# Two attentions and two feed-forwards in one program: key scales by one product with a matrix of means, scores shifted and masked in one VectorE operation, f32 down products, and other orders of loads and splits

## What was changed

In second attention, the means of the squared keys come from one f32 product with a 128x128 matrix of 1/128, so that they stand already repeated on all partitions, and ScalarE takes ln and then exp(-0.5 x) of them; the same pair replaces square root and reciprocal for the layer norm and the query norms, under one table. The query tables are negated, so scores come out negated: one DVE instruction adds the negated mask (it was a bf16 product with the identity), multiplies by the query's scale, writes the result to SBUF and takes the minimum, which is the exponential's bias; the exponential reads SBUF. Score banks are free for the next group once that instruction is done. Group 1's queries are turned on POOL instead of DVE, from ScalarE's copies.

In the second feed-forward the down product and the last product take f32 operands as they are; their weights are no longer split, and what they multiply isn't either. POOL splits WG in two parts, three pieces of seven during first feed-forward and four ahead of the keys of second attention.

At the start, the inputs and weights of first attention and of the context products are laid out so that a partition reads one contiguous stretch of rows (x transposed with a stride to match); the bias load is issued later; a fill of Qt's padding rows runs after the masks on DVE instead of ahead of the first statistics; the addition of the bias to x goes behind the rank picks and three weight splits on POOL.

The diff without declarations of tiles and semaphores, the lists of split pieces, and dropped calls of functions that are gone (shift, high halves of hs). `split_late` now goes through the pieces of WB and WDA alone.

```diff
@@ -185,7 +182,7 @@
...
         dst = words_f32(p.weight[n])
-        src = p.a[n].rearrange("(k p) n -> p k n", p=P)
+        src = p.a[n].rearrange("(p k) n -> p k n" if n in ("WKC", "WVC") else "(k p) n -> p k n", p=P)
...
@@ -290,10 +287,10 @@
...
                 sp.dma_start(p.X[:, 0, :], x[:, 0, :]).then_inc(s_x, 16)
-                sp.dma_start(wk[:, :, :], a["wk0T"].rearrange("(k p) n -> p k n", p=P)).then_inc(s_wk, 16)
+                sp.dma_start(wk[:, :, :], a["wk0T"].rearrange("(p k) n -> p k n", p=P)).then_inc(s_wk, 16)
...
                 sp.dma_start(mask_i[:, :], a["mask_tok"]).then_inc(s_m, 16)
-                sp.dma_start(wv[:, :, :], a["wv0T"].rearrange("(k p) n -> p k n", p=P)).then_inc(s_wv, 16)
+                sp.dma_start(wv[:, :, :], a["wv0T"].rearrange("(p k) n -> p k n", p=P)).then_inc(s_wv, 16)
...
@@ -305,7 +302,9 @@
...
                     sp.dma_start(Qt[rows, G0:2 * G0, :], parked[x].rearrange("(g r) n -> r g n", g=G0)).then_inc(p.loaded["queries"], 16)
-                load_weights(p, sp, "WVC WK WQ")
+                load_weights(p, sp, "WVC")
+                sp.dma_start(bo[:, :], a["bo0"].broadcast_to([P, D])).then_inc(s_bo, 16)
+                load_weights(p, sp, "WK WQ")
...
@@ -349,34 +348,36 @@
...
                 g.memset(p.mean128[:, :], 1.0 / HD1).then_inc(s_eng, 1)
-                g.dma_start(p.mask1[:, :], a["mask1"]).then_inc(p.loaded["mask"], 16)
+                g.memset(p.mask1[:, 0:T1], 0.0)
+                g.dma_start(p.mask1[:, T1:T1 + S], a["mask1"]).then_inc(p.loaded["mask"], 16)
...
                 g.tensor_tensor(p.CTS[:, 1, :, :], CT[:, :, :], p.CTS[:, 0, :, :], ALU.subtract).then_inc(s_cts, 1)
+                rank_picks(p, g, s_picks)
+                split_weights(p, g, "WKC WVC WK")
...
                 g.tensor_tensor(p.X[:, :, :], p.X[:, :, :], bo[:, :].rearrange("p (o d) -> p o d", o=1).broadcast_to([P, TB, D]), ALU.add).then_inc(s_xb, 1)
-                rank_picks(p, g, s_picks)
-                split_weights(p, g, "WKC WVC WK")
...
                     g.tensor_scalar(w, w, p.inv[:, 2:3], MAGIC, ALU.mult, ALU.add).then_inc(s_pass, 1)
+                g.wait_ge(p.loaded["mask"], 16)
+                g.tensor_scalar(p.mask1[:, T1:T1 + S], p.mask1[:, T1:T1 + S], -1.0, None, ALU.mult).then_inc(s_xb, 1)
...
                 act.dma_start(p.X[:, 1, :], a["x"].rearrange("(t p) d -> p t d", p=P)[:, 1, :]).then_inc(s_x1, 16)
-                act.dma_start(CT[:, :, :], a["ctxT"].rearrange("(k p) n -> p k n", p=P)).then_inc(s_ct, 16)
-                act.dma_start(wq[:, :, :], a["wq0T"].rearrange("(k p) n -> p k n", p=P)).then_inc(s_wq, 16)
+                act.dma_start(CT[:, :, :], a["ctxT"].rearrange("(p k) n -> p k n", p=P)).then_inc(s_ct, 16)
+                act.dma_start(wq[:, :, :], a["wq0T"].rearrange("(p k) n -> p k n", p=P)).then_inc(s_wq, 16)
...
                 bring_table(act, ACT.Ln)
-                act.dma_start(bo[:, :], a["bo0"].broadcast_to([P, D])).then_inc(s_bo, 16)
...
@@ -465,10 +466,6 @@
...
                 ch = Chain(v, s_dch)
-                v.wait_ge(s_warm, 1)
-                v.wait_ge(s_fixb, 2)
-                v.tensor_scalar(Qt[ROW_M:ROWS, G0:2 * G0, :].rearrange("p (a b) n -> p a (b n)", b=2), p.warm[ROW_M:ROWS, :].rearrange("p (o n) -> p o n", o=1).broadcast_to([ROWS - ROW_M, G0 // 2, 512]),
-                                fix[ROW_M:ROWS, 0:1], None, ALU.add).then_inc(s_fix, 1)
...
@@ -486,6 +483,10 @@
...
                 v.tensor_scalar(valid[:, :], mask_i[:, :], 0.0, None, ALU.not_equal).then_inc(s_valid, 1)
+                v.wait_ge(s_warm, 1)
+                v.wait_ge(s_fixb, 2)
+                v.tensor_scalar(Qt[ROW_M:ROWS, G0:2 * G0, :].rearrange("p (a b) n -> p a (b n)", b=2), p.warm[ROW_M:ROWS, :].rearrange("p (o n) -> p o n", o=1).broadcast_to([ROWS - ROW_M, G0 // 2, 512]),
+                                fix[ROW_M:ROWS, 0:1], None, ALU.add).then_inc(s_fix, 1)
...
@@ -582,7 +583,7 @@
...
                     for t in range(TB):
-                        mm = pe.transpose(bank[2][:, k * S + t * P:k * S + (t + 1) * P], p.xn[:, t, k * P:(k + 1) * P], p.identf[:, :])
+                        mm = pe.transpose(bank[2][:, k * S + t * P:k * S + (t + 1) * P], p.xn[:, t, k:D:KD], p.identf[:, :])
...
@@ -812,6 +813,7 @@
...
                 split_weights(p, g, "WA")
+                split_weights(p, g, "WG", slice(0, WG_FIRST))
...
@@ -1089,6 +1092,7 @@
...
                 split_weights(p, g, "WV")
+                split_weights(p, g, "WG", slice(WG_FIRST, None))
...
@@ -1097,24 +1101,25 @@
...
                 def turn_queries(u):
-                    late = Chain(g, s_late, 3 * (u - 2))
-                    g.wait_ge(s_xq, u - 1)
+                    late = Chain(g, s_late, 3 * (u - 1))
+                    g.wait_ge(s_xq, u)
                     for i, table in enumerate((CQ, SQ2)):
-                        late.add(g.tensor_tensor(four(QX[:, u - 2, i, :]), four(QX[:, u - 2, i, :]), over(table, 4), ALU.mult))
+                        late.add(g.tensor_tensor(four(QX[:, u - 1, i, :]), four(QX[:, u - 1, i, :]), over(table, 4), ALU.mult))
                     late.wait()
-                    late.link(g.tensor_tensor(words_f32(QT[:, REP1 * u:REP1 * u + REP1, :, :]), four(QX[:, u - 2, 0, :]), four(QX[:, u - 2, 1, :]), ALU.add))
+                    late.link(g.tensor_tensor(words_f32(QT[:, REP1 * u:REP1 * u + REP1, :, :]), four(QX[:, u - 1, 0, :]), four(QX[:, u - 1, 1, :]), ALU.add))
...
                 queries(0)
-                queries(1)
-                turn_queries(2)
-                turn_queries(3)
-                split_weights(p, g, "WG")
-                split_late(p, g, slice(0, IN_ATTENTION))
+                for u in range(1, KV1):
+                    turn_queries(u)
+                split_late(p, g, slice(0, None))
...
             def _(act):
-                norm_roots(p, act, s_var, s_sd)
+                act.wait_ge(s_var, 1)
+                act.activation(p.ln_rs[:, 0, :], p.ln_mv[:, :, 1], ACT.Ln, bias=p.eps[:, 0:1]).then_inc(s_sd, 1)
+                act.wait_ge(s_sd, 1)
+                act.activation(p.ln_rs[:, 1, :], p.ln_rs[:, 0, :], ACT.Exp, scale=-0.5).then_inc(s_sd, 1)
...
@@ -1127,18 +1132,30 @@
...
+                def key_scales(cc):
+                    act.wait_ge(s_kms, cc + 1)
+                    act.activation(krep(cc), bank[cc][:, :], ACT.Ln, bias=p.eps[:, 2:3]).then_inc(s_krms, 1)
+                    act.wait_ge(s_krms, cc + 1)
+                    act.activation(krep(cc), krep(cc), ACT.Exp, scale=-0.5).then_inc(s_krep, 1)
+
+                def turned_by_halves(u):
+                    act.activation(QX[:, u - 1, 0, :], Qb(u)[:, :], ACT.Copy)
+                    act.activation(QX[0:HD1 // 2, u - 1, 1, :], Qb(u)[HD1 // 2:HD1, :], ACT.Copy)
+                    act.activation(QX[HD1 // 2:HD1, u - 1, 1, :], Qb(u)[0:HD1 // 2, :], ACT.Copy).then_inc(s_xq, 1)
+
                 squares(0)
-                act.wait_ge(s_kms, 1)
-                act.activation(p.krms[:, 0, :], bank[0][:, 0:2 * KV1], ACT.Sqrt, bias=p.eps[:, 2:3]).then_inc(s_krms, 1)
-                for u in range(1, KV1):
-                    squares(u)
-                    if u >= 2:
-                        act.activation(QX[:, u - 2, 0, :], Qb(u)[:, :], ACT.Copy)
-                        act.activation(QX[0:HD1 // 2, u - 2, 1, :], Qb(u)[HD1 // 2:HD1, :], ACT.Copy)
-                        act.activation(QX[HD1 // 2:HD1, u - 2, 1, :], Qb(u)[0:HD1 // 2, :], ACT.Copy).then_inc(s_xq, 1)
+                key_scales(0)
+                squares(1)
+                key_scales(1)
+                turned_by_halves(1)
+                squares(2)
+                turned_by_halves(2)
+                squares(3)
                 act.wait_ge(s_qss, KV1)
-                act.activation(rq[:, 0, :], bank[2][:, 0:H1], ACT.Sqrt, bias=p.eps[:, 1:2]).then_inc(s_qrms, 1)
-                bring_table(act, ACT.Exp)
+                act.activation(rq[:, 0, :], bank[2][:, 0:H1], ACT.Ln, bias=p.eps[:, 1:2]).then_inc(s_qrms, 1)
+                act.wait_ge(s_qrms, 1)
+                act.activation(rq[:, 1, :], rq[:, 0, :], ACT.Exp, scale=-0.5).then_inc(s_rq, 1)
+                turned_by_halves(3)
...
@@ -1146,8 +1163,8 @@
...
                     act.wait_ge(s_nb, REP1 * u + h + 1)
-                    act.activation(E[:, u % 2, h, :], Sb(h)[:, :], ACT.Exp, bias=bias[:, u % 2, h:h + 1],
-                                   scale=rq[:, 1, REP1 * u + h:REP1 * u + h + 1], accum_out=sm[:, u % 2, h:h + 1]).then_inc(s_e, 1)
+                    act.activation(E[:, u % 2, h, :], E[:, u % 2, h, :], ACT.Exp, bias=bias[:, u % 2, h:h + 1], scale=-1.0,
+                                   accum_out=sm[:, u % 2, h:h + 1]).then_inc(s_e, 1)
...
@@ -1196,13 +1213,14 @@
...
                 ch = Chain(v, s_dch)
-                norm_means(p, v, ch, s_var, s_sd)
+                norm_variances(p, v, ch, s_var)
+                v.wait_ge(s_sd, 2)
...
```

(110 more changed lines are left out.)

## The program it belongs to

```python
x = x + L0_xattn(layernorm(x), ctx, ctx, mask)     # 32 heads of 8, 8 groups, causal, out projection with bias
x = x + L0_ffn(layernorm(x))                       # 8-bit activations, ternary weights, 256 -> 704 -> 256
x = x + L1_xattn(layernorm(x), ctx)
x = x + L1_ffn(layernorm(x))

def L1_xattn(x, h_ctx_kv):                         # 16 query heads of 128, 4 key heads
    q, k, v = x @ wq, x @ wk, x @ wv
    q, k = rms_norm(q, q_norm_w), rms_norm(k, k_norm_w)          # x * rsqrt(mean(x^2) + eps) * w
    k_ctx, v_ctx = rms_norm(h_ctx_kv @ wk_ctx, k_norm_w), h_ctx_kv @ wv_ctx
    q, k = q * cos + rotate_half(q) * sin, k * cos + rotate_half(k) * sin
    scores = q @ concat(k_ctx, k).T / sqrt(128) + concat(0, causal)   # 256 context keys, 256 own keys
    return softmax(scores) @ concat(v_ctx, v) @ wo

def L1_ffn(x):                                     # 8 experts of rank 64, two chosen by conf * wealth
    for e in range(8):
        g = x @ base_gate + x @ gate_A[e] @ gate_B[e] * 0.25
        u = x @ base_up + x @ up_A[e] @ up_B[e] * 0.25
        h = silu(g) * u
        out += weight[e] * (h @ base_down + h @ down_A[e] @ down_B[e] * 0.25)
```

## The kernel as it stood

| | us |
|---|---|
| measured, median of three (188.76 to 190.26) | 190.0 |
| the profiled execution's own time | 190.65 |
| its span, slowest core | 188.8 |
| spans of the eight cores | 184.9 to 188.8 |
| busy PE / DVE / ACT / POOL | 174.0 / 129.1 / 96.8 / 94.1 |
| second attention starts / ends (barrier) | 74.2 / 138.2 |
| transposes of group 0, 1, 2, 3 begin | 102.2, 110.2, 119.9, 129.1 |
| largest value of a head's scores (DVE, 128x512 f32 from PSUM), sixteen of them, each | 0.69 |
| POOL turns group 2's queries and splits them, from / to | 94.2 / 99.5 |
| POOL's last split before the barrier ends | 137.5 |

### Its profile

The page is one execution under the profiler, slowest core; times in us unless marked ns, Lnnn a source line. Parts: engine busy times, 40 slices in busy tenths (PEclk is TensorE's granted clock), DMA queues, the critical chain, the costliest instruction groups (busy, mean ns, idle before and its releaser), DMA issues. The chain is left out here.

```text
span 188.8 us, 3675 instructions; the slowest of 8 cores (184.9 to 188.8 us)
## 1 busy us (share of the span) xinstructions
PE 174.0 (92%) x1389; PEld 125.5 (66%) x1389; DVE 129.1 (68%) x298; ACT 96.8 (51%) x197; POOL 94.1 (50%) x127
## 2 busy tenths in 40 slices
PE   7579999999998998999999999989979999999993
PEld 2267666566567644699846555749838898888862
DVE  6725777888968997499796979462058716666762
ACT  2208899445646535536589487573433742232220
POOL 8903951999500824401799999999950000000000
PEclk9969999999999999999999999999999999999999
DMA  5649938999998000799990000000000000000000
GB/s 148 70 90 250 313 81 234 268 280 311 313 276 326 28 0 0 208 298 285 304 352 33 0 0 0 3 0 0 0 2 3 0 3 0 3 0 2 3 0 28
DMA packets 13061, 21.32 MB, mean 113 GB/s; under 512 B 1907, under 2 KB 8948, under 8 KB 12788
## 3 DMA queue, kind: packets, MB, share of 16 engines
q1 hardware_dynamic: 11814, 20.20, 35.8%
q10 hardware_dynamic: 942, 0.79, 2.4%
q0 software_dynamic: 288, 0.10, 0.5%
HBM read 20.85 MB, written 0.33 MB: 112 GB/s over the span
## 5 line engine op out<-in xcount | busy, mean ns | idle before, releaser
L1727 PE MATMUL d<-zm,WB 128*128 128x256 bf16 x168 | 19.3, 272 | 0.3 <-DVE zm L1603 0.3
L510 DVE TENSOR_REDUCE NM<-pair 128x2 bf16<-128x512 f32 (+1 forms) x24 | 16.0, 687 | 4.4 <-PE pair L650 2.1
L1727 PEld LDWEIGHTS d<-zm,WB 128*128 128x128 bf16 x168 | 16.3, 98 | 2.3 <-issue 0.5
L940 POOL TENSOR_TENSOR WB<-WB 128x448 bf16<-128x448 f32 x16 | 15.0, 979 | 0.0
L1149 ACT ACTIVATE E<-c,bias,rq 128x512 f32<-128x512 f32 x16 | 12.3, 772 | 5.2 <-DVE bias L1248 5.2
L1383 PE MATMUL c<-ropeT,kv_room 128*128 128x512 f32 (+2 forms) x40 | 14.1, 468 | 0.9 <-DVE ropeT L1263 0.9
L452 ACT ACTIVATE PT<-pair 128x512 f32<-128x512 f32 x24 | 12.7, 611 | 3.3 <-PE pair L674 3.3
L88 PE MATMUL pair<-warm 128*128 128x512 bf16 x37 | 10.6, 426 | 3.4 <-DMA wq<-wq0T_in 2.1
L1366 PE MATMUL c<-kv_room,QT 128*128 128x512 bf16 x48 | 13.0, 387 | 0.1
L1243 DVE TENSOR_REDUCE nm<-c 128x1 f32<-128x512 f32 x16 | 10.9, 686 | 2.5 <-PE c L1367 2.1
L82 ACT ACT_TABLE_LOAD x8 | 10.3, 1283 | 3.1 <-issue 3.0
(11 more groups left out here) (292 smaller groups left out, 452.8 us busy)
## 6 DMA issues: line engine op xcount, KB each, us to landing
WB<-WB_in SPq DMA_DIRECT2D x1, 3584.0 KB, 17.0
WQ<-WQ_in SPq DMA_DIRECT2D x1, 2048.0 KB, 14.1
WO<-WO_in SPq DMA_DIRECT2D x1, 2048.0 KB, 20.4
WG<-WG_in SPq DMA_DIRECT2D x1, 1792.0 KB, 22.9
WDA<-WDA_in SPq DMA_DIRECT2D x1, 1792.0 KB, 24.5
raw<-w12T_in SPq DMA_DIRECT2D x1, 1408.0 KB, 9.4
WA<-WA_in SPq DMA_DIRECT2D x1, 1024.0 KB, 13.1
WD<-WD_in SPq DMA_DIRECT2D x1, 896.0 KB, 20.1
```

The costliest lines, as they stand in the source:

```text
L510: v.tensor_reduce(out, src, AX.X, ALU.max, negate=True).then_inc(s_fa, 1)
L940: return g.tensor_tensor(half(words, 1), words_f32(words), half(words, 0), ALU.subtract)
L1727: mm = pe.matmul(lora(m, w), half(p.WB[:, w, t, m * P:(m + 1) * P, :], x), zm[:, y, w, t, :], start=(i == 0), stop=(i == 3 * ET1 - 1))
```

## A guess before measuring

TensorE's streamed columns were taken to bound second attention's groups and second feed-forward, query weights the start. Terms -1.2 - 1.4 - 1.3 - 0.3 + 0.8 - 1.2 = -4.6 us: 190.0 to 185.4 us, range 182.8 to 188.2.

## On the chip

The edit cost 3.1% of the run time.

The changed kernel takes 196.23 us (median of four, 195.07 to 198.02) against 190.13 us (188.76 to 191.13) for the kernel before: 1.031 times the time, 95% interval 1.021 to 1.040. It is slower, where 4.6 us less were forecast. Medians here are of all runs, while ratios leave out executions in a slower state that every kernel falls into at times; without its one such run (198.02 us) the changed kernel's median is 195.81 us, from which differences to it are counted.

What follows compares the result with a forecast made beforehand.

Steps and rivals of the forecast that it cites:

- slower: Whole kernel: outcome given chance 0.05; its strongest way was the fused instruction lengthening four groups, to about 192 us.
- the start: Start of kernel: query weights wq arrive near 9 instead of holding the projection until 10.60; -1.2 us.
- second attention's front: Before second attention's groups: repeated scales go, scores start about 0.8 us earlier, group 0's transposes 1.4 us earlier.
- the loop: Second attention's groups: twelve mask products go, -1.3 us, and shift's short operations in the last group, -0.3 us.
- the doubling: Second attention's groups: fused add, scale and minimum takes twice 0.69 us, about 1.4 us longer in each of four groups.
- second feed-forward: Seven down products in f32 cost +0.8 us; at the end, -1.2 us.
- that term: Kernel's end: 0.9 us of rounding goes, half of the last 1.54 us of products runs under DVE's work; -1.2 us.

## Afterwards

### Why the prediction was wrong

**Main cause.** The change moves POOL's weight splits and VectorE's work onto each other, in two places, and TensorE, made to wait there, then also runs at half speed. It is shown from both sides. With POOL's splits rearranged so that WQ's and WG's meet neither VectorE's rounding nor its quantizing in first attention and first feed-forward, and the rest of the change left as it is, the changed kernel falls from 196.23 to 188.67 us, to or just below the kernel before (0.995 times its time, 0.991 to 1.000). Some of that is a stall which the kernel before had as well: its first rounding took 2.7 to 4.1 us, where this run has 0.88. Added to the kernel before, the new order of WG's splits alone makes it 2.1 us slower (192.15 against 190.03) and the new start alone 1.9 us slower (191.90). So slower came true in a way that the prediction, which gave it 0.05, did not name.

**Point 1, the start: right in sign, and passed on as a gain, which was the step that failed.** The prediction took 1.2 us off the start, since the first projection waited for wq, and let it run through to the end. The start itself did better. On core 5 the projection began at 11.04 us before (the 10.60 of the prediction is two products ahead of it that nothing reads) and begins at 8.96 after; at the weight scales of first feed-forward the median core stands at 32.4 instead of 34.4 us, the latest at 33.0 instead of 36.2. But some 12 us later VectorE rounds W12 while POOL splits WQ, and this rounding ends 0.75 us after POOL's last split, on all cores before and on seven of eight after. So POOL's end set this stage already before the change, and a VectorE that comes earlier only stands longer: begun at 47.8 us on one core before, the rounding took 2.92 us; begun at 44.2 us on one after, 8.28 us.

The change also moves that end back, in the median of the cores from 48.4 to 51.2 us. POOL splits WK when it has landed (at 34.0 us on core 6, after 2.4 us of idling), and between the splits of WK and those of WQ it now adds the bias (1.27 us, done ahead of both in the kernel before) and negates the mask (0.86 us, new). The last output projection starts at 50.8 to 53.2 us once POOL splits WQ behind the roundings, and at 50.5 to 57.3 us in the changed kernel.

Of this the Trainium skill, page "SBUF — State Buffer", section "SBUF: two separate sides", says that VectorE in its faster modes and GpSimd share a port pair which one of them holds for a whole instruction, while the other blocks. By that rule, an f32 rounding from SBUF to SBUF loses against splits issued first. The trace agrees that it blocks instead of sharing: 8.28 us for 0.88 us of work. It shows more than one instruction's hold: VectorE stood until the last of eight splits (8.01 us together) had ended.

**Point 2, POOL's order in first feed-forward: left out of the sum.** The change puts three splits of WG there (3.31 us), and the prediction has no term for what VectorE does beside them. Quantizing went from 0.59 and 0.97 us to 1.12 and 1.68, TensorE's wait from 0.21 to 1.62 us, and the stretch to the transposes from 7.4 to 8.8 us on every core. With all of WG's splits late again the changed kernel took 191.95 us, about 4 us less.

**Point 3, what an idle TensorE costs: left out.** The prediction priced a wait at its length. In the kernel after, windows with granted clocks of 0.50 and 0.67 follow the waits, and the work behind them is up to twice as long: twelve score products took 4.48 us there and 5.28 us on the same core once the splits were rearranged, but 2.88 us with eight products that nothing reads put into TensorE's idle time. The plainest case is the run in which POOL only waited with WQ until VectorE had rounded. It removed the stall and took 200.53 us, since TensorE then stood 5.02 us at the barrier and had a granted clock of 0.50 from 57 to 67 us (core 6). The Trainium skill, page "TensorE: Matmul & The Clock Gate", section "Part 1: The HAM clock gate", has the two levels of 1.2 and 2.4 GHz and an idle array that drops to the lower; the trace agrees, 0.50 in the window from 52 to 56 us.

**Point 4, second attention's front: forecast 1.4 us shorter, measured 1.0 to 2.3 us longer.** From the first key product to group 0's transposes it is 24.2 us before on seven of eight cores, and 25.2 to 26.5 after. The products that repeat the key scales did go, and the first exponential came 0.6 us earlier after the first key product (17.6 us instead of 18.2, core 5). But the scores, forecast 0.8 us earlier, began 0.4 us later (15.6 us after the first key product instead of 15.2, core 5): TensorE now waits 1.22 us for ScalarE's square of the last queries, behind three copies, and 0.67 us for the low half of group 0's queries. A half-speed stretch follows, on this core from 95 to 98 us. The size of the term was near the truth, if these costs stay away: with all of WG's splits late, the one core without a half-speed stretch took 22.9 us, 1.3 us less than before. With the splits rearranged and TensorE's idle time filled, six cores took 23.7 us, 0.5 us less; there POOL's splits of WA stand ahead of the keys.

**Point 5, the loop: forecast 1.6 us less, measured 0.4 to 0.7 us** on seven of eight cores (34.2 to 34.4 instead of 34.9 us). Even this is in part a loss of the front that the loop gets back: on cores whose front had no half-speed stretch, in later runs, the loop took 34.7 us. The mask products are gone and VectorE's fused add, scale and minimum takes 0.75 us where the maximum took 0.69, so the doubling that the prediction feared as its way to slower didn't happen. One group gained nothing (core 5): VectorE's two divisions there took 2.31 instead of 1.59 us, beside POOL's splits of WDA, and TensorE's wait for the copy behind them rose from 0.85 to 1.28 us.

**Point 6, second feed-forward: forecast 0.4 us less, measured 0.2 us less.** Down products cost 0.43 instead of 0.34 us, close to the forecast (seven of them 0.6 us, forecast 0.8). At the end the nine products that keep TensorE busy (1.94 us) stand in its queue ahead of the last ones, and now hold them, since what they bridged has become shorter; half of the last products was to run under VectorE's work, and none does. From the last expert products to the end it is 3.7 us instead of 4.5, so 0.8 us less, where 1.2 was forecast. (The two parts named for that term, 0.9 us and half of 1.54, make 1.7; it is 1.2 only with 0.11 us more for each of the four last products in f32, which the text doesn't say.)

**What stays open.** Whether VectorE gets in between two splits differs from core to core: on core 1 of the kernel after, the roundings took 2.3 us together, the first one begun before POOL's WQ splits, the second (0.93 us) in the middle of them. With WG's splits early in the kernel before, core 2 too rounded in 1.07 and 1.31 us, both inside POOL's run. No run tells what decides it. How the loss divides between stalls and half speed isn't settled to the microsecond either. No run changed the start's parts one by one, so how much of the stall comes from VectorE's earlier start and how much from POOL's later end is not measured.

### What to carry to other kernels

Before a gain is passed on, look which engine ends the next stage: here VectorE's rounding already ended with POOL's splits, and POOL is tied to a load's landing and got more work ahead of them. So list, for each engine that gets work earlier or later, what its neighbours do at that time: VectorE's SBUF-to-SBUF roundings beside GpSimd's splits are the pair that cost here. An engine's free time is free for the others only if nothing on the critical path shares something with it, and a wait of TensorE should be priced with the clock behind it, not at its length alone. Products that keep TensorE busy have to be re-counted when the gap that they fill becomes shorter.

### What of the hardware was not expected

- One VectorE instruction (128x1408, f32 to bf16, 0.88 us alone) was held until the last of eight back-to-back GpSimd instructions had ended, 8.28 us on one core, and ended 0.75 us after it, on all eight cores before and seven of eight after; with the faster start alone the two roundings took 7.9 to 9.2 us together on six of eight cores.
- Removing a stall made the kernel slower: 200.53 against 196.23 us, by a barrier wait of 5.02 us and the half-speed stretch behind it (0.50 from 57 to 67 us).
- Eight products of 128x512 that nothing reads, put into TensorE's idle time, shortened the critical path: the score products behind them went from 5.28 to 2.88 us on one core.
